# A new order of the engines' lists in an eight-core post-norm decoder layer, and smaller first loads

### What is the reference?

```python
x = _layernorm(x + self_attention(x))       # 16 heads of 16, relative time bias, Wq Wk Wv Wo with biases
x = _layernorm(x + cross_attention(x, ctx)) # 16 heads of 16, Wq Wkv Wout
x = _layernorm(x + fp4_ffn(x))              # w_down(silu(w_gate x) * (w_up x)), I = 704

def fp4_linear(x, w):                       # both sides quantised in blocks of 16 along the last dim
    return jnp.einsum('bsk,nk->bsn', fp4_quant_dequant(x), fp4_quant_dequant(w))

def fp4_quant_dequant(x):
    xb = x.reshape(shape[:-1] + (shape[-1] // 16, 16))
    scale = jnp.maximum(jnp.max(jnp.abs(xb), axis=-1, keepdims=True) / 6.0, 1e-12)
    xn = xb / scale
    return (_GRID[searchsorted(_MID, abs(xn))] * sign(xn) * scale).reshape(shape)
```

### What does the change do?

In the first stage the loads before the first matmul are cut into smaller ones and reordered, the biases are split into high and low parts on two partitions alone, and the output biases move from the start to step 13. Weight quantisation starts one step later, the four loads of the second attention's memory are spread over steps 4, 7, 9 and 12, and 60 matmuls of ones are put ahead of the first projection. In the second stage all four lists have a new order: on VectorE the rounding of x and that of h are interleaved; PE does the high products ahead of the waits for low parts; POOL takes both halves of h one after the other, the first norm's and the other norms' work ahead of them; of several waits the one for the semaphore that comes last is put last. The arithmetic of the second stage is the same.

```diff
@@ SyncE
-            sp.dma_start(small_sb[:, 0:first], small[:, 0:first]).then_inc(s["first_in"], 16)
-            sp.dma_start(wself[:, 0:2, :, :], w_self[:, 0:2]).then_inc(s["wqk_in"], 16)
-            sp.dma_start(xt_a[:, 0:XT_LOAD, :, :], xt[:, 0:XT_LOAD]).then_inc(s["xt_in0"], 16)
-            sp.dma_start(small_sb[:, first:SMALL_WIDTH], small[:, first:SMALL_WIDTH]).then_inc(s["small_in"], 16)
+            first, rest = SMALL["bq_bk"].start, SMALL["bq_bk"].stop
+            sp.dma_start(small_sb[:, 0:first], small[:, 0:first]).then_inc(s["first_in"], 16)
+            sp.dma_start(wself[:, 0, :, :], w_self[:, 0]).then_inc(s["wq_in"], 16)
+            sp.dma_start(xt_a[:, 0, :, :], xt[:, 0]).then_inc(s["xt_in_first"], 16)
+            sp.dma_start(wself[:, 1, :, :], w_self[:, 1]).then_inc(s["wk_in"], 16)
+            for row in (0, ROWS):
+                sp.dma_start(small_sb[row:row + 1, first:rest], small[row:row + 1, first:rest])\
+                  .then_inc(s["bqk_in"], 16)
+            sp.dma_start(small_sb[:, rest:SMALL_WIDTH], small[:, rest:SMALL_WIDTH]).then_inc(s["small_in"], 16)
+            sp.dma_start(xt_a[:, 1:XT_LOAD, :, :], xt[:, 1:XT_LOAD]).then_inc(s["xt_in0"], 16)
@@ TensorE, start
+            for n in range(WARM):
+                pe.matmul(bank[3][:, 0:P], ones[:, :], ones[:, :], start=True, stop=True)
...
-            project_qk_a(0, 0, 2 * KC).then_inc(s["qk_a"], 1)
+            project_qk_a(0, 0, KC)
+            pe.wait_ge(s["w_split"], 2)
+            project_qk_a(0, KC, KC).then_inc(s["qk_a"], 1)
@@ TensorE, second stage
                     pe.wait_ge(s["xt_high_b"], sc + 1)
                     take_off(scores[:, 0, :], flat(xt16_b[:, 0, :, :])).then_inc(s["xt_rest_b"], 1)
...
+                    project_query(0)
+                    project_query(1)
...
+                if sc is not None:
+                    pe.wait_ge(s["xt_b"], sc + 1)
+                    project_query(2).then_inc(s["q_ps_b"], 1)
...
-                    gate_or_up(0, 0)
-                    gate_or_up(1, 0)
+                    high_gate_or_up(0, 0)
+                    pe.wait_ge(s["xt_c"], ga + 1)
+                    low_gate_or_up(0, 0).then_inc(s["gate0"], 1)
+                    high_gate_or_up(1, 0)
@@ GpSimd, second stage
-                    dequantise(0, ga)
...
-                    dequantise(1, ga)
+                    pool.wait_ge(s["rnd0"], ga + 1)
+                    taken0 = mark(take_off(0))
+                    pool.wait_ge(s["rnd1"], ga + 1)
+                    taken1 = mark(take_off(1))
+                    ready(taken1)
+                    scale_h(1)
+                    ready(taken0)
+                    scale_h(0)
@@ VectorE, start
-            low_weights(wself16, wself, 2, 1, 2)
             low_heads_a(0)
-            for n, row in enumerate((bo_row, bout_row)):
-                link(dve.tensor_copy(out_bias[:, n, :], row))
-                link(dve.tensor_tensor(out_mid[:, n, :], row, out_bias[:, n, :], ALU.subtract))
-                link(dve.tensor_scalar(out_mid[:, n, :], out_mid[:, n, :], gates[:, 3:4], None, ALU.mult))
...
+            low_weights(wself16, wself, 2, 1, 3)
             for i in range(TILES + 1):
...
-                if i < PIECES:
+                p = i - FIRST_PIECE
+                if 0 <= p < PIECES:
@@ VectorE, second stage
+                if ga is not None and cx is not None:
+                    at_least(dve, "hf0", ga)
+                    round_h[0].scales()
+                    dve.wait_ge(s["h1"], ga + 1)
+                    round_h[1].maxima(hh[:, 1, :])
...
+                    round_x.divide(x2[:, cx % 3, :])
+                    round_x.exponents()
+                    round_x.scales()
+                if ga is not None and cx is not None:
+                    round_h[1].reciprocal()
+                if cx is not None:
+                    added = mark(round_x.add())
+                    ready(added)
+                    rounded = mark(round_x.take_off())
+                if ga is not None and cx is not None:
+                    round_h[1].divide(hh[:, 1, :])
+                if cx is not None:
...
+                    dve.tensor_tensor(blocks(xq[:, :]), blocks(xn_c[:, :]), spread(xs_c[:, 0, :]), ALU.mult)\
+                       .then_inc(s["xq_c"], 1)
+                if ga is not None and cx is not None:
+                    round_h[0].divide(hh[:, 0, :])
+                    round_h[1].exponents()
...
+                if ga is not None and cx is not None:
+                    round_h[1].constants()
+                    round_h[1].add().then_inc(s["rnd1"], 1)
+                    round_h[0].constants()
...
+                    round_h[0].add().then_inc(s["rnd0"], 1)
```

More of the change, by code:

```diff
@@ L49 @@
 PIECE = 3 * P
+FIRST_PIECE = 1
 FIRST_FILL = 3
+MEM_LOAD = {4: (0, 3), 7: (1, 6), 9: (2, 8), 12: (3, 11)}
 FIRST_CROSS = 10
+WARM = 60
 SMALL = {}
@@ L245, in _ @@
             for i in range(TILES):
[L246 to L250, removed]
+                if i in MEM_LOAD:
+                    n, rounded = MEM_LOAD[i]
+                    sp.wait_ge(s["wq_rounded"], rounded)
+                    tiles = slice(n * XT_LOAD, (n + 1) * XT_LOAD)
+                    sp.dma_start(mem_t[:, tiles, :], ctxt[:, tiles]).then_inc(s["mem_in" + str(n)], 16)
                 sp.wait_ge(s["ctxn_a"], i + 1)
@@ L473, in _, with project_query @@
                 o, sc, cx, ga, dn = (tile_of(r, stage) for stage in range(5))
-                def gate_or_up(kind, half):
-                    at = kind * I + half * HALF
[L477 to L484, removed]
+                def project_query(n):
+                    x_part, w_part = PARTS[n]
+                    for c in range(KC):
+                        for kc in range(KC):
+                            ins = pe.matmul(bank[3][:, c * P:(c + 1) * P],
+                                            wcross16[:, w_part, 0, kc, c * P:(c + 1) * P], xt16_b[:, x_part, kc, :],
+                                            start=(n + c + kc == 0), stop=(x_part == 1 and kc == KC - 1),
+                                            skip_group_check=True)
+                    return ins
@@ new lines, in gate_or_up_part, with high_gate_or_up @@
+                def gate_or_up_part(kind, half, n):
+                    x_part, w_part = PARTS[n]
+                    at = kind * I + half * HALF
+                    for c in range(KC):
+                        ins = pe.matmul(scores[:, 2 * half + kind, 0:HALF], xqt16[:, x_part, c, :],
+                                        wgu[:, w_part, c, at:at + HALF], start=(n + c == 0),
+                                        stop=(x_part == 1 and c == KC - 1))
+                    return ins
+                def high_gate_or_up(kind, half):
+                    gate_or_up_part(kind, half, 0)
+                    gate_or_up_part(kind, half, 1)
@@ L590, in _ @@
                 if dn is not None:
[L591 to L595, removed]
+                    take_off_h(0)
+                    take_off_h(1)
+                    at_least(pe, "stat_f", dn)
                     down(0)
@@ L744, in output, with copy_query @@
                     normalise(y_sb[:, tile % 2, :], nf).then_inc(s["y"], 1)
+                def copy_query(part, src, m):
+                    return act.activation(flat(a.q[:, 0, part, m, :, :]), src[:, 0:KC * P], ACT.Copy,
+                                          scale=qk_scale[:, m:m + 1])
                 def copy_part_b(part):
@@ L788, in _ @@
                 if sc is not None:
-                    act.wait_ge(s["q_rest_b"], sc + 1)
-                    copy_queries(0, bank[3], 1).then_inc(s["q_low_b"], 1)
+                    at_least(act, "pv_b", sc - 1)
+                    act.activation(a.v[:, sc % 2, :, 0:HD], v_b[:, sc, :].rearrange("p (h d) -> p h d", h=H),
+                                   ACT.Copy).then_inc(s["v_b"], 1)
                 if ga is not None:
                     gate_tanh(1)
-                if sc is not None and "maxima " + str(sc) in MEM_TILES:
-                    copy_keys_values("maxima " + str(sc))
-                if dn is not None:
-                    for part in range(2):
-                        act.wait_ge(s["ht_ps" + str(part)], dn + 1)
-                        at_least(act, "down_c", dn)
-                        copy_h(0, part).then_inc(s["ht_high" + str(part)], 1)
-                    for part in range(2):
-                        act.wait_ge(s["ht_rest" + str(part)], dn + 1)
-                        copy_h(1, part).then_inc(s["ht" + str(part)], 1)
+                if sc is not None:
+                    copy_query(1, bank[3], 1).then_inc(s["q_low_b"], 1)
+                    if "maxima " + str(sc) in MEM_TILES:
+                        copy_keys_values("maxima " + str(sc))
                 if tile_of(r - 1, DOWN) is not None:
                     output(tile_of(r - 1, DOWN))
+                if dn is not None:
+                    at_least(act, "down_c", dn)
```

(128 more changed lines are left out.)

241 lines of the change are left out of this document (106 added, 135 removed).

### What did one profiled run look like?

The page is one execution under the profiler, slowest core; times in us unless marked ns, Lnnn a source line. Parts: engine busy times, 40 slices in busy tenths (PEclk is TensorE's granted clock), DMA queues, the critical chain, the costliest instruction groups (busy, mean ns, idle before and its releaser), DMA issues.

```text
span 485.3 us, 17010 instructions; the slowest of 8 cores (479.2 to 485.3 us)
## 1 busy us (share of the span) xinstructions
PE 408.1 (84%) x5796; PEld 294.8 (61%) x5796; DVE 376.9 (78%) x970; ACT 290.2 (60%) x595; POOL 146.2 (30%) x257
## 2 busy tenths in 40 slices
PE   1599989898978878688899999989998999887794
PEld 1466657566656866466666666666666666665352
DVE  3679899898844223759999989998999999898852
ACT  2277877778868566445655665666566556654222
POOL 1124232322211331113244235433532442344211
PEclk9879999999989998998999999999999999999899
DMA  8931112121271200000000110111011000000000
GB/s 184 333 119 17 22 12 26 14 24 15 26 184 14 46 23 23 24 24 2 25 24 13 34 35 3 35 34 34 1 36 34 23 15 14 13 2 13 11 12 23
DMA packets 42323, 18.98 MB, mean 39 GB/s; under 512 B 34048, under 2 KB 40192, under 8 KB 42112
## 3 DMA queue, kind: packets, MB, share of 16 engines
q1 hardware_dynamic: 42240, 17.90, 15.2%
HBM read 13.70 MB, written 4.19 MB: 37 GB/s over the span
## 4 chain that ended last, share of the span: by engine, by line
PE 46%; DVE 26%; issue 15%; ACT 8%; DMA 2%; DVEq 1%; POOL 1%; ACTq 0%; SPq 0%; POOLq 0%
PE scores L481 8%; DVE mx L970 8%; PE work L292 5%; PE work L345 4%; PE work L494 4%; ACT e L628 3%; PE work L351 3%; PE work L282 3%; PE scores L321 3%; PE work L396 2%; PE scores L364 2%; PE work L298 2%; DMA xt_a<-xt 2%; PE scores L311 2%; DVE q L946 2%
## 5 line engine op out<-in xcount | busy, mean ns | idle before, releaser
L970 DVE TENSOR_REDUCE mx<-scores 128x8 bf16<-128x1024 f32 x64 | 76.8, 1224 | 0.9 <-PE scores L311 0.5
L628 ACT ACTIVATE e<-scores 128x1024 f32<-128x1024 f32 x64 | 62.4, 1035 | 6.9 <-PE scores L328 6.8
L481 PE MATMUL scores<-wgu,xqt 128*128 128x352 f16 x384 | 65.1, 313 | 0.0
L885 POOL TENSOR_TENSOR tg<-tg,hm 128x352 f32<-128x352 f32 x30 | 31.2, 1039 | 103.0 <-DVE tg L1112 103.0
L735 ACT ACTIVATE hqt<-work 128x384 f16<-128x384 f32 x64 | 28.0, 488 | 43.2 <-PE work L364 35.2
L481 PEld LDWEIGHTS scores<-wgu,xqt 128*128 128x128 f16 x384 | 36.3, 98 | 19.0 <-issue 0.4
L653 ACT ACTIVATE scores<-bias_kq 128x1024 f32<-128x1024 f32 x32 | 32.8, 1024 | 18.2 <-DVE mx L970 18.1
L618 ACT ACTIVATE q<-work,qk_scale 128x256 f16<-128x256 f32 x96 | 40.2, 474 | 3.4 <-PE work L282 2.2
L345 PE MATMUL work<-e,v 128*32 128x128 f32 x1024 | 37.2, 286 | 4.5 <-issue 3.1
L494 PE MATMUL work<-wdn,hqt 128*128 128x256 f16 x288 | 36.3, 273 | 0.0
L345 PEld LDWEIGHTS work<-e,v 128*32 128x32 f32 x1024 | 27.5, 113 | 10.8 <-issue 8.2
(11 more groups left out here) (162 smaller groups left out, 997.4 us busy)
## 6 DMA issues: line engine op xcount, KB each, us to landing
wraw<-w_ffn SPq DMA_DIRECT2D x3, 768.0 KB, 12.4
xt_a<-xt SPq DMA_DIRECT2D x4, 512.0 KB, 14.1
x_o<-x SPq DMA_DIRECT2D x16, 128.0 KB, 2.9
ctx_dram<-ctx SPq DMA_DIRECT2D x16, 128.0 KB, 3.7
wraw<-ctxt SPq DMA_DIRECT2D x4, 512.0 KB, 8.5
att<-ctx_dram SPq DMA_DIRECT2D x16, 128.0 KB, 2.4
out<-y_sb SPq DMA_DIRECT2D x16, 128.0 KB, 1.7
wself<-w_self SPq DMA_DIRECT2D x2, 512.0 KB, 8.9
```

Of the source, the lines that this page charges most:

```text
L481: ins = pe.matmul(scores[:, 2 * half + kind, 0:HALF], xqt16[:, x_part, c, :], wgu[:, w_part, c, at:at + HALF], start=(x_part + w_part + c ...
L628: act.activation(t.e[:, 2 * pair:2 * pair + 2, :, :].rearrange("p g h n -> p (g h n)"), scores[:, 2 * pair:2 * pair + 2, :].rearrange("p g ...
L885: link(pool.tensor_tensor(tg[:, half, :], tg[:, half, :], hm[:, half, :], ALU.subtract))
L970: dve.tensor_reduce(at[:, 2 * pair:2 * pair + 2, :, 0], scores[:, 2 * pair:2 * pair + 2, :].rearrange("p g (h k) -> p g h k", k=P), AX_X, ...
```

### How fast was the old version?

| | before |
|---|---|
| median of 3 runs | 486.06 us (485.48 to 488.59) |
| profiled execution | 486.81 us, span of its slowest core 485.3 us |
| spans of the eight cores | 479.2 to 485.3 us |
| busy: PE, DVE, ACT, POOL | 84%, 78%, 60%, 30% of the span |
| chain that ended last | PE 46%, DVE 26%, issue 15%, ACT 8%, DMA 2% |

### Faster or slower?

New time over old: 0.9747, so faster.

The changed kernel takes 474.79 us (median of 4 runs, lowest 473.62), the kernel before in the same runs 486.40 us: a ratio of 0.9747, 95% interval 0.9697 to 0.9797, or 11.6 us. Its profiled execution took 475.68 us.

The account below looks back on a forecast made before the run. The prediction took the start to be bound by the first x load and bias work, the second stage by nearly full VectorE and PE. Its sum was 486 - 7 (start) - 6 (steady steps) = 473 us, range 464 to 480.

Parts of the forecast that it names:

- Start, forecast 7 us: First stage's start: x's load wait falls about 4 us, bias chain's 3.5 us goes; first maxima and later steps 7 us earlier.
- priced at 0.5 us: Start: rounding the value weights, which takes the bias work's place on VectorE, costs some 0.5 us.
- Steady step, forecast 0.4 us: Second stage: VectorE's two operations undisturbed by POOL, 0.8 us less in each of 15 steps; 0.4 counted, 6 us.
- doubt that PE can follow only in part: Second stage: PE, at 91% busy, follows VectorE's 0.8 us saving only partly, so 0.4 us a step.
- The slower way: Second stage: PE waits for x's rounded tile and POOL's lump, 1 us lost in each of 16 steps; 495 us, slower 0.04.

### Why the time was forecast rightly and most of the steps to it wrongly

**The main cause.** Each steady step of the second stage became shorter, from 16.69 to 15.83 us. In the two traces the lead over the kernel before grows by 10.4 us over the twelve steps from tile 3 to tile 15, and the last output comes 11.1 us earlier. None of the parts that were tried alone does that. The step had two limits close together: PE's waits for ScalarE's copies, and VectorE's operations that are held up beside POOL. In the table "POOL late" means that POOL starts on h only when VectorE has rounded both halves; the query projection's third product is moved behind the output projection:

| second stage | step, us | time, us |
|---|---|---|
| before | 16.69 | 486.4 |
| before, POOL late | 16.67 | 483.3 |
| before, POOL late, third query product moved | 16.18 | 480.5 |
| the same, VectorE's and POOL's lists new | 16.04 | 481.2 |
| changed, POOL beside VectorE again | 16.43 | 483.5 |
| changed | 15.83 | 474.8 |

The step column is the one to compare; the changed rows also have the new start and the spread loads. Keeping POOL away from VectorE alone is worth 0.02 us a step in the old lists and 0.58 in the new ones. Moving the query's third product behind the output projection, with ScalarE's two copies, is worth 0.49 once POOL is late. The move without POOL late was not run, so that the old lists needed both is argued from the chains and not shown. Which part of PE's and ScalarE's remaining new order gives the last 0.21 us was not taken apart.

**Start, forecast 7 us: mis-sized.** The prediction took the wait for x's load and the work on the output biases off the start and let the later steps follow. Both did go, and the first maxima come 5.5 us earlier. But they then wait for the value weights, put in front of them and priced at 0.5 us. VectorE's list reaches the maxima only at 17.12 us, right behind that load's chain (11.12 us of it on the load), though PE has begun the first scores at 13.14 us and VectorE stands idle for 2.72 us before it rounds these weights. And the lead does not last. The two steps up to the values of tile 2 lose 1.8 us of it; in the first of them PE stands still for 1.51 us without a wait that the profile shows, and on five other cores for 1.77 to 2.87 us. The weight piece moved out of the first step comes back in step 12, which grows from 7.70 to 8.82 us. At tile 13 of the first stage the four profiled kernels with the old start stand at 135.3 to 137.3 us and the five with the new one at 133.8 to 134.9: on average 1.9 us are left of the 7.

**The spread loads: not counted.** The prediction passed over the four loads of the second attention's memory. In the kernel before they come in one burst, and PE stands still for 3.14 us in a step of 12.24 us; with the loads spread that step takes 7.69 us, 4.5 us less. Put back into one burst in the changed kernel, they cost 2.9 us in that step, and on the other cores 0 to 3.3.

**Steady step, forecast 0.4 us: half the measured 0.86, and the reason only half right.** The prediction saw that VectorE's operation took 0.74 us instead of 0.34 beside POOL and that the new order undoes it. It does: all take 0.33 to 0.34. But it took VectorE's time for the step's. With that alone done in the kernel before, VectorE's busy time fell by 5.4 us in 130 and the step stayed at 16.67 us, because the chain ran over PE and two copies of ScalarE. The prediction's doubt that PE can follow only in part was right. The read that was missing is the chain of one steady step of the kernel before, and its waits from 300 to 430 us (who waited for whom: us in total, times, longest):

```profile
358.04 0.39 ACT xt_b L747
358.43 0.14 issue
358.56 0.38 PE work L529 x4
```

```profile
PE work L529 <- ACT xt_b L747: 3.2, 8, 0.4
```

PE stands idle for 0.4 us behind ScalarE's copy in each of eight steps, and in the step from 355 to 373 us VectorE's slow operations are not on the chain.

That VectorE's operation is held up by POOL is seen in its end: in the kernel before the one of 0.74 us begins at 376.10 and ends 0.21 us after POOL's, which ends at 376.63. The Trainium skill says on this, in "SBUF — State Buffer", section "Who interferes with whom", that VectorE in its two-port mode and GpSimd share a port pair, and that the second to issue blocks until the first is done. The trace agrees in the order of the two ends; in which mode VectorE's operation runs it does not show.

**Run-out: not counted, 5.8 us lost.** In the last two steps the new order puts 26 and 22 filler matmuls of PE behind a copy of ScalarE, and the output of the tile before ahead of ScalarE's copies of the last h. With both put back the kernel took 471.05 us instead of 474.79, 3.7 us less by the medians; in the traces its last output came 5.9 us earlier, and the run-out took 33.2 us instead of 38.5, against 32.7 in the kernel before.

**The slower way: not seen as a loss.** The prediction feared 1 us a step from x's rounded tile standing behind h's work and from POOL's operations in one lump. The step fell instead.

So start and steady step were off by 5 us too much and about 4 too little, and the two terms left out, 4.5 us won and 5.8 lost, nearly cancel. The sum of 13 us met 11.6 by that, which is luck.

### What carries over to other kernels?

Before a slow operation is given a price, follow the chain through one steady step: an engine that is 92% busy need not set the step, and where two limits lie close together, taking away one of them wins little. Where a pipeline's lists are reordered for the steady step, read its first and last steps separately, since the last tile has no later work to hide a wait. Ask of every bulk load in a running stage what stands still while it comes in.

### What did the runs show of the hardware that was not expected?

PE can stand still without any semaphore while a burst of loads comes in: 3.14 us in the kernel before at a DMA share of 1.10 and 349 GB/s (139 to 142 us), 2.20 us with the burst put back. The trace's records of single DMA packets point to PE's own instructions, held up by the loads. The page of the kernel before shows 49 packets and 0.80 MB on an instruction queue, some 16 KB each. On each of its eight cores PE stands still in front of the same matmul, for 1.83 to 3.54 us, and goes on 1.1 to 1.5 us after one of these packets has landed, a packet that starts 10.8 to 12.5 us after the one before it. In the changed kernel the packet ahead of the matmul that stalls with the burst put back starts 4.9 to 8.2 us after the one before it and lands 3.1 to 5.6 us ahead of that matmul, and PE stands still there for at most 0.14 us. The Trainium skill, "Runtime: NRT & Kernel Launch", section "Instruction fetch mechanics", says that every sequencer fetches its next block of 16 KiB over a DMA queue of its own, and that this is mostly hidden. The size agrees with the page of the profile. That the queue of these packets is PE's is inferred from the times, as no record names its engine; if it is, the fetch was not hidden in this stall.

Such a stall can cost twice. After the 3.14 us the granted clock is 0.66 over the next 5 us, so part of them ran at the lower of its two levels, and the same 32 matmuls take 1.71 us instead of 1.08. On the six cores of the kernel before that stood still for 2.86 to 3.54 us this clock is 0.50 to 0.68; on the two that stood still for 1.83 and 1.85 us it is 1.00.
